# Keys times values by heads in four column groups of TensorE, at the start of the batch loop

### What does this kernel compute?

```python
q = (decoder_seq @ Wq.T + bq).reshape(B, T_dec, N_HEADS, D_HEAD)      # 8 batches of 64 rows, 16 heads of 32
k = (encoder_seq @ Wk.T + bk).reshape(B, T_enc, N_HEADS, D_HEAD)      # 8 batches of 1601 rows of 512
v = (encoder_seq @ Wv.T + bv).reshape(B, T_enc, N_HEADS, D_HEAD)
kv = jnp.einsum('bthd,bthe->bhde', k, v)                              # 32x32 for each head
att = jnp.einsum('bqhd,bhde->bqhe', q, kv) * scale
...
A = jnp.einsum('mhd,nhd->hmn', q_weight, q_weight) * inv_sqrt_d
PXAV = jnp.einsum('tbhm,mhd->tbhd', PXA, v_weight)                    # needs q_weight^T v_weight for each head
```

### Which lines change?

Each 128x128 diagonal block of keys times values becomes four products of a 128x32 stationary operand and 32 moving columns. Each writes its 32x32 block into one of four groups of 32 partitions, and the four groups share the same 32 columns of PSUM. VectorE's copy spreads these 32 columns over the four groups of the row and masks them, with as many elements written as before. The same is done for the product of the second block's value and query weights, whose factor INV1 moves into a later copy. In TensorE's program the product moves from the end of the loop's body to its beginning, with the index of the batch two back; one call follows the loop. The sequence of products that is executed is the same as before.

```diff
+        def head_block(t, c, j):
+            return t[D1 * j:D1 * j + D1, D1 * c:D1 * c + D1]
+        def by_head_of(t):
+            return t.rearrange("p (c j d) -> p c j d", j=4, d=D1)
+        def spread_heads(t):
+            return t[:, 0:P].rearrange("p (c d) -> p c d", d=D1).unsqueeze(2).broadcast_to([P, KC, 4, D1])
+        near_heads = headmask[:, :].rearrange("p (j d) -> p j d", d=D1).unsqueeze(1).broadcast_to([P, KC, 4, D1])
...
                 for c in range(KC):
                     for k in range(KC):
-                        cols = slice(c * P, (c + 1) * P)
-                        mm = pe.matmul(bank[7][:, cols], kv[:, k, cols], kv[:, 4 + k, cols], start=(k == 0), stop=(k == KC - 1))
+                        for j in range(4):
+                            cols = slice(c * P + D1 * j, c * P + D1 * j + D1)
+                            mm = pe.matmul(head_block(bank[7], c, j), kv[:, k, cols], kv[:, 4 + k, cols], start=(k == 0), stop=(k == KC - 1))
...
                 for c in range(KC):
-                    cols = slice(c * P, (c + 1) * P)
                     for k in range(KC):
-                        mm = pe.matmul(bank[6][:, cols], wk[:, k, cols], mb[:, k, cols], start=(k == 0 and not (last and c)),
-                                       stop=(k == KC - 1 and not last), skip_group_check=last)
+                        for j in range(4):
+                            cols = slice(c * P + D1 * j, c * P + D1 * j + D1)
+                            mm = pe.matmul(head_block(bank[6], c, j), wk[:, k, cols], mb[:, k, cols],
+                                           start=(k == 0 and not (last and c)), stop=(k == KC - 1 and not last), skip_group_check=last)
                 if last:
                     for c in range(KC):
-                        cols = slice(c * P, (c + 1) * P)
-                        mm = pe.matmul(bank[6][:, cols], left[:, cols], right_of(b)[:, cols], start=False, stop=True, skip_group_check=True)
+                        for j in range(4):
+                            cols = slice(c * P + D1 * j, c * P + D1 * j + D1)
+                            mm = pe.matmul(head_block(bank[6], c, j), left[:, cols], right_of(b)[:, cols],
+                                           start=False, stop=True, skip_group_check=True)
...
-            def kv_of(b, first, halfway, between):
+            def products_of(b, first, halfway, between):
                 m_part(b, 0, first)
                 m_part(b, 1, first)
                 halfway()
                 m_part(b, 2, first)
                 m_part(b, 3, first)
                 between()
-                kv_part(b)
...
             gram(1, False)
-            kv_of(0, True, lambda: mirror(1), lambda: g_transposes(1))
+            products_of(0, True, lambda: mirror(1), lambda: g_transposes(1))
             with pe.Fori(2, B - 1) as b:
+                kv_part(b - 2)
                 gram(b, False)
-                kv_of(b - 1, False, lambda: mirror(b), lambda: g_transposes(b))
+                products_of(b - 1, False, lambda: mirror(b), lambda: g_transposes(b))
+            kv_part(B - 3)
             gram(B - 1, False)
...
-                dve.tensor_tensor(kv[:, b, :].rearrange("p (k n) -> p k n", n=P), bank[6][:, :].rearrange("p (k n) -> p k n", n=P),
-                                  headmask[:, :].unsqueeze(1).broadcast_to([P, KC, P]), ALU.mult).then_inc(kv_done, 1)
+                dve.tensor_tensor(by_head_of(kv[:, b, :]), spread_heads(bank[6]), near_heads, ALU.mult).then_inc(kv_done, 1)
...
-            dve.scalar_tensor_tensor(out=cb[:, :, :], in0=bank[7][:, :].rearrange("p (k n) -> p k n", n=P), scalar=INV1,
-                                     in1=headmask[:, :].unsqueeze(1).broadcast_to([P, KC, P]),
-                                     op0=ALU.mult, op1=ALU.mult).then_inc(c_done, 1)
+            dve.tensor_tensor(by_head_of(cb[:, :, :].rearrange("p k n -> p (k n)")), spread_heads(bank[7]), near_heads,
+                              ALU.mult).then_inc(c_done, 1)
...
-                dve.tensor_copy(vv[:, g, :], vv_bank(g)[:, :]).then_inc(vv_done, 1)
+                dve.tensor_scalar(vv[:, g, :], vv_bank(g)[:, :], INV1, None, ALU.mult).then_inc(vv_done, 1)
```

### What does the profiler show before the change?

One profiled execution on the slowest core, in us unless ns is written; L12 is line 12 of the kernel. 1 busy time (PEld: TensorE's weight loads), 2 busy tenths in 40 slices (PEclk: granted clock), 3 DMA queues, 4 the chain that ended last, 5 costly groups with the idle time before them and its releaser, 6 DMA issues.

```text
span 650.1 us, 9775 instructions
## 1 busy us (share of the span) xinstructions
PE 616.6 (95%) x3964; PEld 529.6 (81%) x3968; DVE 370.1 (57%) x399; ACT 212.8 (33%) x308; POOL 227.5 (35%) x202
## 2 busy tenths in 40 slices
PE   3998999999999999999999997799999999999998
PEld 3977989898989989896878986577788788888886
DVE  5768182644527082643595456853655885887461
ACT  4244250513434250613411585222322121352420
POOL 6967546462616355460334000200333344100000
PEclk9999999999999999999999969889999999999999
DMA  8921413120312314005001310110753113487701
GB/s 326 388 79 66 139 66 138 65 109 28 129 73 73 129 65 137 1 18 172 3 1 66 93 47 3 65 66 0 181 164 117 66 66 113 87 236 208 198 2 65
DMA packets 24992, 65.69 MB, mean 101 GB/s; under 512 B 2392, under 2 KB 2392, under 8 KB 21888
## 3 DMA queue, kind: packets, MB, share of 16 engines
q1 hardware_dynamic: 24960, 65.23, 31.1%
HBM read 64.05 MB, written 1.18 MB: 100 GB/s over the span
## 4 chain that ended last, share of the span: by engine, by line
PE 87%; DVE 6%; ACT 4%; issue 2%; DMA 1%; POOL 0%; ACTq 0%; DVEq 0%
PE bank L274 10%; PE bank L276 10%; PE bank L275 9%; PE mir L274 5%; PE mir L275 5%; PE mir L276 5%; PE bank L842 5%; PE mir L786 4%; PE mir L789 4%; PE acc L775 3%; PE acc L779 3%; PE mir L781 2%; PE mir L777 2%; PE acc L776 2%; PE acc L780 2%
## 5 line engine op out<-in xcount | busy, mean ns | idle before, releaser
L418 POOL TENSOR_TENSOR psum_tmp<-psum_tmp,raw 128x512 f32<-128x512 f32 (+1 forms) x88 | 139.1, 1581 | 37.0 <-DVE lo L1276 28.8
L1276 DVE TENSOR_TENSOR lo<-raw,hi 128x2048 fp32r<-128x2048 f32 (+1 forms) x32 | 70.5, 2244 | 28.6 <-ACT hi L498 28.6
L479 POOL TENSOR_TENSOR sx<-sx,raw 128x512 f32<-128x512 f32 x32 | 41.1, 1292 | 97.6 <-DVE raw L1566 97.6
L672 ACT ACTIVATE hi<-raw 128x2048 fp32r<-128x2048 f32 x14 | 26.8, 1913 | 101.7 <-PE bank L276 101.7
L498 ACT ACTIVATE hi<-raw 128x2048 fp32r<-128x2048 f32 (+1 forms) x32 | 49.4, 1590 | 8.2 <-DMA raw<-in_ctx 8.2
L1282 DVE COPY par<-mir 128x512 f32<-128x512 f32 x8 | 5.5, 692 | 80.8 <-PE mir L789 80.8
L274 PE MATMUL bank<-wvh,gh 128*128 128x512 f32 x128 | 50.9, 398 | 0.0
L276 PE MATMUL bank<-wvh,gl 128*128 128x512 f32 x128 | 50.0, 391 | 0.0
L275 PE MATMUL bank<-wvl,gh 128*128 128x512 f32 x128 | 49.9, 390 | 0.0
L507 ACT ACTIVATE par<-mir 128x512 f32<-128x512 f32 x16 | 8.7, 595 | 124.8 <-PE mir L789 124.8
L775 PE MATMUL acc<-hi 128*128 128x384 f32 (+1 forms) x104 | 36.5, 351 | 12.6 <-DVE lo L1276 12.6
(11 more groups left out here) (308 smaller groups left out, 1589.0 us busy)
## 6 DMA issues: line engine op xcount, KB each, us to landing
raw<-in_ctx SPq DMA_DIRECT2D x24, 1024.0 KB, 4.9
raw<-in_ve SPq DMA_DIRECT2D x8, 1024.0 KB, 5.2
raw<-in_oe SPq DMA_DIRECT2D x8, 1024.0 KB, 5.5
wk<-gm_rows SPq DMA_DIRECT2D x8, 512.0 KB, 8.7
g<-gm_rows SPq DMA_DIRECT2D x8, 512.0 KB, 9.1
raw<-in_ctx SPq DMA_DIRECT2D x8, 130.0 KB
xres<-in_x SPq DMA_DIRECT2D x1, 1024.0 KB, 9.5
mb<-in_WqT SPq DMA_DIRECT2D x1, 1024.0 KB, 13.8
```

What stands on the lines that cost most here:

```text
L418: pool.tensor_tensor(psum_tmp[0:k, :], (raw[:, 0, :] if t == 1 else psum_tmp[0:k, :]), raw[0:k, t, :], ALU.add).then_inc(ctx_sum, 1)
L479: pool.tensor_tensor(v, v, tmp[:, i % 2, :].rearrange("p (h k) -> p h k", k=D2), ALU.add).then_inc(v_added, 1)
L1276: dve.tensor_tensor(lo[0:k, r, :], raw[0:k, r, :], hi[0:k, r, :].bitcast(F32), ALU.subtract).then_inc(ctx_lo, 1)
```

### What were the times without the change?

| | before |
|---|---|
| median of three runs | 649.4 us (648.73 to 650.73) |
| the profiled execution: time, span | 651.82 us, 650.1 us |
| TensorE matmul busy (PE) | 616.6 us, 95% |
| TensorE weight load busy (PEld) | 529.6 us, 81% |
| VectorE busy (DVE) | 370.1 us, 57% |
| ScalarE busy (ACT) | 212.8 us, 33% |
| GpSimd busy (POOL) | 227.5 us, 35% |
| chain that ended last | PE 87%, DVE 6%, ACT 4%, issue 2%, DMA 1% |
| granted TensorE clock, mean | 0.979 |

### Faster or slower?

New time over old: 0.9704, so faster.

The changed kernel took 631.15 us (median of four runs, 626.41 to 634.26) against 650.07 us before (648.73 to 651.02). The ratio is 0.9704, with a 95% interval of 0.9635 to 0.9773: 3% faster. The prediction was 647.9 us, with a range from 638 to 651.5 us.

A forecast was written before the change was run, and what follows sets the result against it. TensorE, 95% busy, was taken to bound the kernel. Nine products gaining 0.15 us each (1.3 us) and 0.2 us from the rank-two product were the summed gains; the forecast was 647.9 us, between 638 and 651.5.

The forecast's parts named there:

- nothing shows that weight loads and issue go faster than that; I take 26 ns: Keys times values: 128 narrow matmuls keep the 26 ns pace of a series with 128 moving columns, needing 3.34 us.
- The case of about 630 us: Tail without a row to bear it: 32 moving columns quarter the pace, each product ending near 1.2 us.
- The cost of changing shape: Between narrow matmuls and the next shape: 0.20 us instead of 0.03; entry partly hidden by ScalarE's copy, exit not.
- rank-two product: The last batch's rank-two product on TensorE, forecast to gain 0.2 us more, beyond the nine products.
- main term: Keys times values in eight batches and the two weights' product: 3.60 to about 3.45 us each, 1.3 us for nine.
- costs nothing: TensorE's batch loop: the jump now stands before a stage that begins with a wait, at no cost.
- The prediction's slow case: Both shape changes cost 0.20 us unhidden, 0.4 us lost behind the loop's jump: 4.1 us a product, 653.5 us.

### Why was the prediction wrong?

**The main cause.** Keys times values took 3.60 us of TensorE's time in each batch, and 1.23 us when the four heads of a block are multiplied side by side, each with a 32-wide stationary operand and 32 moving columns. The loop's period fell from 36.40 to 34.06 us at the same granted clock, and nine such products give 21 us, of which 19 us net are left. It needs narrow stationary operand, few moving columns and the four groups together: with 128 moving columns in the four groups the kernel took 650.8 us (27.0 ns a matmul), with 32 moving columns against a full 128-wide stationary operand a product still took 3.59 us (112 ns a matmul, the load), and with all the narrow matmuls in one group it took 4.17 us (31.8 ns each), where the four groups give one each 8.7 ns.

**The step that failed: "nothing shows that weight loads and issue go faster than that; I take 26 ns".** The 26 ns were measured on series that move 128 columns. They were read as the pace of a narrow matmul, whatever it moves. But the kernel's code spreads that series, too, over the four groups of 32 partitions, and the runs show that the pace goes with the moving columns: in four groups the product itself took 27.0 ns a matmul with 128 moving columns and 8.7 ns with 32. So 26 ns was the time of 128 moving columns, shared by four groups: 4 x 26 = 104 ns for one group (an estimate; no run has 128 moving columns in one group), close to the 115 ns of a full-width matmul with 128 columns. With a quarter of the columns a group needs 4 x 8.7 = 35 ns, near the 31.8 ns measured for a single group. The term was to be 128 x 8.7 ns = 1.11 us, not 3.34 us, and this alone is 2.2 us in each of nine products. The case of about 630 us, with the product at 1.2 us, had been written down as a tail without a row to bear it. There was indeed no row with few columns and narrow operands, and a floor was then assumed from its absence. The Trainium skill, TensorE: Matmul & The Clock Gate, section "The mechanism", says that tiles at different positions of the array overlap, and draws this for four row groups with starts about 4 ns apart. This trace agrees in kind, for column groups, with 8.7 ns from start to start. The same page of the Trainium skill, section "Wait — 56ns, not 53.3ns?", says that starts never come closer than about 25 ns however few the columns. The 31.8 ns in one group are in line with that, and the 8.7 ns over four groups show that it does not hold across groups.

**The cost of changing shape was smaller than said.** The prediction added 0.20 us, read from another series, for going from the narrow operands to the next shape. In the changed kernel the last narrow matmul starts at 187.18 + 1.30 - 0.20 = 188.28 us and the Gram at 188.41 us: 0.13 us. The entry disappears behind the wait for ScalarE's last copy, which ends at 187.13 us, 0.05 us before the product starts.

**The rank-two product gained more than said.** 0.2 us had been forecast; in the chain that ended last it went from 1.10 to 0.44 us, with its moving columns and stationary operand cut in the same way as in the main term.

**The place in the loop: "costs nothing" held for the changed kernel, but what it saves was missed.** The prediction said that a loop's jump ahead of a stage that begins with a wait costs nothing; the changed kernel's five periods differ by 0.08 us at most, with no stall. With the narrow product, however, the place is worth 11.8 us: the product at the end of the loop's body took 643.0 us. There its 256 instructions are used up in 1.2 us, and TensorE then stood still once for 4.18 us and for 0.3 to 0.4 us behind every jump; a lower granted clock followed the long stall (0.92 in that period). With 128 moving columns, at a third of the pace, the place was worth 2.3 us (650.8 us at the beginning, 653.1 us at the end): the stall was 0.87 us, and the later jumps were free. With the loop written out the jumps' cost vanished, and stalls of 2.46 and 1.04 us stayed. So the jump costs something behind quick instructions and nothing behind slow ones, and the long stalls need no jump. The prediction's slow case had put the loss behind the jump, and there the changed kernel has none. That the stalls are waits for code is inferred: a packet of the instruction queue stands 2.1 to 2.5 us ahead of the resumption at all four, in three kernels; but the changed kernel has 28 such packets and no stall of this kind. Why the code would come late at these places and in time elsewhere stays open; no run moved the code alone.

**What the prediction had no term for: a wait and the clock.** The products and the rank-two product together would have given 21.8 us, and the spans differ by 19.0 us. Between the last two products 2.4 us should have been gained and 4.5 us were lost. TensorE, done earlier, stood 1.62 us for VectorE there (0.84 us before), and then worked for 13.66 us at a granted clock of 0.51, close to the lower of its two levels (0.50, 1.2 GHz), where the kernel before had 1.00 all along. Some 4 us gained elsewhere make up part of these 6.9 us. The same stretch had a clock of 0.74 in both kernels with the narrow product at the body's end, with and without the jump, and 0.94 to 1.00 in the three whose products ran at 27 to 32 ns a matmul; what brought it down is not shown. The changed kernel's runs spread over 8 us, and the clock is at most a part of that: two of them took 629.5 and 626.4 us at the same mean of 0.986.

### What carries over to other kernels?

When only diagonal blocks of a product are used, cut both the stationary operand and the moving columns to the block and spread the blocks over the column groups; narrow operands with 128 moving columns gave nothing here (650.8 us), nor did 32 moving columns with the full operand (667.3 us) or both cuts within one group (654.3 us); all three together gave 19 us. A pace read from a series belongs to its number of moving columns and of groups: multiply it back to one group before calling it a floor. Try a stage of many very short instructions at more than one place of a loop: here it cost nothing extra at the beginning of the body, behind a wait, and 11.8 us just ahead of the jump. And look at the stretch behind a stage that was made faster: here a wait and a lower clock took 6.9 us there.

### What was not expected of the hardware?

Matmuls with 32x32 outputs in four column groups start 8.7 ns apart, each with its own weight load, against 31.8 ns in one group. TensorE can use up 256 instructions in 1.2 us and then stall for up to 4.18 us with nothing in the trace but a packet of the instruction queue. With full stationary operands and only 32 moving columns the granted clock fell near the end of a product and stayed low into the work behind it (0.91 over a period, 3.1 us lost; one run), although TensorE was busy all the time (39.46 of 39.49 us).
